# The tail of a Mamba scan reordered: the last chunk's tiles loaded within its loop, the gated residual added there, and the skip matmuls, the output projection and the statistics moved up

## The chip, the cores and the metric

The kernel runs on the 8 cores of one Trainium2 chip. Its time is the device time of the slowest core, in microseconds (us), the median of several executions. TensorE is called PE, VectorE DVE, ScalarE ACT, GpSimd POOL; SP is the engine that issues the DMAs. A clock is the share of PE's full speed (2.4 GHz) that the chip granted; 0.5 is 1.2 GHz.

## What is computed

The reference, cut to what matters for the change:

```
def reference(x (2, 2048, 256), ...):
    sa, ca, ga, sb, cb, gb = modulation(c)            # one row of each per sequence
    h = layernorm(x) * (1 + ca) + sa
    x = x + ga * mamba(h)                             # mamba(h) ends in  out + h
    h = layernorm(x) * (1 + cb) + sb
    x = x + gb * ffn(h)
    return x

def mamba(h):                                         # 512 inner channels, 64 states
    u, z = silu(conv(rmsnorm(h) @ W_in.T)), ...
    state = exp(delta * A) * state + delta * u * B    # a scan over the 2048 tokens
    y = sum_over_states(state * C) + u * D
    return (y * silu(z)) @ W_out.T + h                # the last h is the gated residual

def ffn(x):                                           # 8 experts, gated, per token
    n1 = layernorm(x);  rw = softmax(masked(cosine(n1, sim) - sigmoid(gates)))
    q, k, v = sum over experts of (n1 @ proj[e]) * rw[e]
    hs = x + attention_output(softmax(causal(q k.T)) v, rw)
    return hs + experts(layernorm(hs))
```

## The kernel before

Each sequence is worked on by four cores. All four run the whole scan of their sequence; the queries of the attention, the experts and the output rows are shared out among them (`own` picks a core's 128 rows out of each chunk of 512).

The 2048 tokens are `CH` = 4 chunks of 512. A chunk is a loop over the `NS` = 64 states, one state a step, 256 steps in all. In a step `k`, ACT makes `dBT` (L1283) and `dA` (L1294); PE transposes `dBT` tile by tile into one of `DR` = 3 banks `dBu` (L1001); DVE scans four tiles of 512 tokens (L1673) into one of five state buffers (`hst`, `hst`, `out_w`, `first_keys`, `first_values` by turns); POOL multiplies that state by the row of C in `cbc` (L1451, two states' rows per load of L660, two such buffers); and PE, `LAG` = 2 steps later, adds the product into `yT` (L1015). Work for the neighbouring chunks ("side work") is set into the steps by hand-written tables of step numbers (`FILL`, `KV_STEPS` and their like); it goes through bank `side`.

Of a finished chunk `c`, `load_back(c)` (L709 to L712) brings `u`, `z`, the modulated input `h` (transposed, `hb`, in the trace `hn`) and the rows of `x` back from DRAM: four DMAs on SP, 3 MB in all, counted by the semaphore `s_back`. For the chunks 0 to 2 this is issued at the third step of the next chunk. For the last chunk it is issued behind the loop. Before it issues, it waits for the logits of the chunk before it (unit "g", steps 28 and 29).

Behind the loop comes what this text calls the tail. Each engine has its own list, run strictly in that order, and semaphores tie them together:

- PE: `turn_y` (16 pairs of a transpose of `duT`, L910, and the skip product with `diag_d`, L912, for D), `early_scores(0)` and `(1)` (L1077, L1080: scores of the first own queries against the keys of earlier chunks), four `out_product` (L923 with `wo`, L926 with `hb` and `diag_ga`), `early_turn` and `early_values` (L1090, L1100) for 0 and 1, `early_scores(2)`, `turn_n` (L935), `kv_product` 0 (L972), `logits` (L946, L949), then the other `kv_product` units with `early_turn(2, ..)` and `early_values(2)` among them. A `kv_product` unit needs a bank that DVE's `combine` empties; there are seven.
- ACT: `keep_y` (L1240, copies `yT` to `duT`), `early_exp`, `keep_turned` (L1358), `keep_values` (L1362), the square roots (L162, L164), `keep_n` (L1247), `square_n` (L1256), and `gate_exp` (L1260) behind the last `keep_values`.
- DVE: `gate_y` (L1535), `early_bias(0)` and `(1)` (L1732 to L1735), `add_out` (L1541), the layernorm statistics (L230, L233, L157), `pick_x`, `norm_first`, `second_stats`, `norm_second` (L1595), `pick_h`, `early_bias(2)`, the gate (L1602 to L210), `gate_second` (L215 on, behind `gate_exp`), `pick_n`, and `combine` (L1645, L1647) for the units 0 to 17.

The attention over the last chunk and the experts follow.

## Time and profile before

| | us |
|---|---|
| median of 3 runs | 1769.3 (1767.3 to 1771.11) |
| the profiled execution, its own time | 1768.38 |
| its span, slowest core (5) | 1766.6 |
| spans of the other cores | 1742.0 to 1764.2 |
| busy on core 5: PE, DVE, ACT, POOL | 85%, 86%, 80%, 68% of the span |
| end of the loop's last product to the end of the q, k, v part (the tail), core 5 | 1568.8 to 1658.3 |

All rows below are of core 5 unless they name another. A row of the timeline gives the start, the duration, the engine, the line, the operation with its output and inputs, how many instructions it groups, and in brackets how long the engine had been idle and what released it. A weight load (PEld) runs beside PE's matmuls. A matmul of f32 operands shows as two instructions, a transpose as one.

### The profile page before, as it was taken

How to read it: one execution, taken by the hardware profiler on the slowest of the kernel's cores; microseconds unless marked ns; L12 is line 12 of the kernel's file. 1: busy time of each engine (PE TensorE's matmuls, PEld its weight loads, DVE VectorE, ACT ScalarE, POOL GpSimd, SP SyncE). 2: the span in 40 equal slices, each digit the busy share in tenths (PEclk: the TensorE clock that was granted, in tenths of full speed). 3: DMA queues.
4: the chain of work that ended last, by engine and by line, in shares of the span. 5: the costliest groups of instructions: out<-in, count | busy, mean ns of one | idle time of the engine just before them, and what ended most of it. 6: DMA issues, size and time to landing. Idle time of an engine off the chain costs nothing. (4 is left out here: it accounts for less than half of the span.)

```text
span 1766.6 us, 27891 instructions; the slowest of 8 cores (1742.0 to 1766.6 us)
## 1 busy us (share of the span) xinstructions
PE 1508.6 (85%) x10340; PEld 1275.3 (72%) x10340; DVE 1521.7 (86%) x2035; ACT 1422.0 (80%) x2317; POOL 1201.9 (68%) x469
## 2 busy tenths in 40 slices
PE   5779977977798788999898889899987989988988
PEld 3368766767686677788786768788876878876645
DVE  3299998989899999999999998999999999965643
ACT  2599999999898889999897998999988989932121
POOL 1079978889697787888787786798877878830000
PEclk8677898989999999999998998999989999998879
DMA  3325233223632324226643323246322112360400
GB/s 87 98 56 65 49 60 52 90 43 55 161 61 50 53 49 87 68 53 120 102 81 36 76 40 91 53 67 143 78 51 52 54 54 61 72 179 19 154 2 12
DMA packets 78902, 125.17 MB, mean 71 GB/s; under 512 B 5744, under 2 KB 38000, under 8 KB 77232
## 3 DMA queue, kind: packets, MB, share of 16 engines
q1 hardware_dynamic: 78768, 123.40, 34.1%
q8 instruction: 82, 1.34, 0.3%
q14 instruction: 52, 0.43, 0.1%
HBM read 109.23 MB, written 14.16 MB: 70 GB/s over the span
## 5 line engine op out<-in xcount | busy, mean ns | idle before, releaser
L1001 PE MATMUL dBu<-ident,dBT 128*128 128x128 f32 x4096 | 664.0, 287 | 168.5 <-ACT dBT L1283 50.5
L1001 PEld LDWEIGHTS dBu<-ident,dBT 128*128 128x128 f32 x4096 | 484.0, 146 | 313.1 <-DVE hst L1673 69.0
L1283 ACT ACTIVATE dBT<-duT,bT 128x512 f32<-128x512 f32 x1024 | 653.2, 710 | 41.3 <-PE dBu L1001 40.7
L1294 ACT ACTIVATE dA<-delta,a_neg 128x512 f32<-128x512 f32 x1024 | 652.6, 710 | 0.1
L1673 DVE TENSOR_TENSOR_SCAN hst<-dA,hlast,dBu 128x512 f32<-128x512 f32 x408 | 488.9, 1260 | 35.7 <-PE dBu L1001 20.0
L1451 POOL TENSOR_TENSOR hst<-hst,cbc 128x2048 f32<-128x2048 f32 x102 | 464.6, 4555 | 30.9 <-DVE mark L1759 23.2
L1673 DVE TENSOR_TENSOR_SCAN out_w<-dA,hlast,dBu 128x512 f32<-128x512 f32 x208 | 249.7, 1259 | 29.7 <-PE dBu L1001 22.9
L1015 PE MATMUL yT<-ident,hst 128*128 128x128 f32 x1632 | 252.7, 280 | 5.2 <-ACT duT L1240 4.1
L1673 DVE TENSOR_TENSOR_SCAN first_keys<-dA,hlast,dBu 128x512 f32<-128x512 f32 x204 | 245.9, 1261 | 12.0 <-PE dBu L1001 9.1
L1673 DVE TENSOR_TENSOR_SCAN first_values<-dA,hlast,dBu 128x512 f32<-128x512 f32 x204 | 245.0, 1260 | 6.4 <-ACT dA L1294 3.5
L1451 POOL TENSOR_TENSOR first_keys<-first_keys,cbc 128x2048 f32<-128x2048 f32 x51 | 232.2, 4554 | 23.5 <-DVE mark L1759 15.8
L1451 POOL TENSOR_TENSOR first_values<-first_values,cbc 128x2048 f32<-128x2048 f32 x51 | 232.3, 4554 | 16.2 <-DVE mark L1759 12.8
L1451 POOL TENSOR_TENSOR out_w<-out_w,cbc 128x2048 f32<-128x2048 f32 x51 | 232.1, 4550 | 14.6 <-DVE mark L1759 9.9
L1015 PEld LDWEIGHTS yT<-ident,hst 128*128 128x128 f32 x1632 | 198.4, 145 | 5.9 <-issue 4.5
L1015 PE MATMUL yT<-ident,out_w 128*128 128x128 f32 x832 | 129.7, 281 | 0.5 <-DVE out_w L1765 0.5
L1015 PE MATMUL yT<-ident,first_values 128*128 128x128 f32 x816 | 128.0, 281 | 0.5 <-ACT duT L1240 0.5
L1015 PE MATMUL yT<-ident,first_keys 128*128 128x128 f32 x816 | 126.8, 280 | 0.0
L972 PE MATMUL side<-wkv,n1T 128*128 128x256 f32 x408 | 104.7, 387 | 4.8 <-DVE acc L1647 3.6
L1015 PEld LDWEIGHTS yT<-ident,out_w 128*128 128x128 f32 x832 | 102.1, 146 | 0.7 <-DVE out_w L1765 0.7
L1015 PEld LDWEIGHTS yT<-ident,first_values 128*128 128x128 f32 x816 | 100.7, 147 | 0.7 <-issue 0.7
L1015 PEld LDWEIGHTS yT<-ident,first_keys 128*128 128x128 f32 x816 | 99.5, 145 | 0.0
L972 PEld LDWEIGHTS side<-wkv,n1T 128*128 128x128 f32 x408 | 71.9, 193 | 12.9 <-DVE acc L1647 4.2
(304 smaller groups left out, 1279.2 us busy)
## 6 DMA issues: line engine op xcount, KB each, us to landing
cbc<-c_dram SPq DMA_DIRECT2D x128, 512.0 KB, 7.0
wkv<-in_kv SPq DMA_DIRECT2D x32, 256.0 KB, 7.8
win<-in_WinT SPq DMA_DIRECT2D x8, 512.0 KB, 6.8
u_dram<-u SPq DMA_DIRECT2D x4, 1024.0 KB, 10.5
z_dram<-zs SPq DMA_DIRECT2D x4, 1024.0 KB, 11.6
xm<-u_dram SPq DMA_DIRECT2D x4, 1024.0 KB, 12.8
u<-z_dram SPq DMA_DIRECT2D x4, 1024.0 KB, 15.3
wkv<-in_q SPq DMA_DIRECT2D x16, 256.0 KB, 6.5
```

The lines of the kernel that those rows point to most:

```text
L972: last = nc.tensor.matmul(bank[:, e * width:(e + 1) * width], rows, w, start=(k == 0), stop=(k == KC - 1))
L1001: last = nc.tensor.transpose(dst, dBT[q][:, i, cols], ident[:])
L1015: last = nc.tensor.matmul(yT[:, i, m * P:(m + 1) * P], hst[k % HR][:, m, i * P:(i + 1) * P], ident[:], is_transpose=True, start=(n == 0 an ...
L1283: last = nc.scalar.activation(dBT[q][:, i, :], duT[c % 2][:, i, :], ACT.Copy, scale=bT[c % 2][:, i, n:n + 1])
L1294: nc.scalar.activation(dA[k % 2][:, m, :], delta[c % 2][:, m, :], ACT.Exp, scale=a_neg[:, m, n:n + 1]).then_inc(s_dA, 1)
L1451: nc.gpsimd.tensor_tensor(state, state, cbc[g % 2][:, w, :].unsqueeze(1).to_broadcast([P, ND, BANK]), ALU.mult).then_inc(s_hc, 1)
L1673: nc.vector.tensor_tensor_scan(hst[k % HR][:, m, :], dA[k % 2][:, m, :], dBu[at % DR][:], hlast[:, m, n:n + 1], ALU.mult, ALU.add).then_in ...
```

## The change

It has five parts.

1. `load_back(3)` is issued at step 30 of the last chunk (`BACK_LAST`), behind the load of `cbc` of that step and ahead of that for the steps 32 and 33, no longer behind the loop.
2. Units "hx" in the steps 34, 36, 37 and 38 of the last chunk: PE forms `hb` times `diag_ga` (`skip_h`, two matmuls each), and DVE adds each to `x1` one step later (`add_skip`, L1577 in the new code). `out_product` of the last chunk has only the products with `wo` left. POOL waits for DVE's mark of those steps.
3. In the tail PE runs all 16 products with `diag_d` ahead of its wait for `keep_y`, then the 16 transposes, then `out_product`, and only then `early_scores(0)` and `(1)`; `early_turn(1, ..)` and `early_values(1)` move behind the logits, and the `kv_product` unit between `early_turn(i, i)` and `early_values(i)` is gone from there.
4. DVE forms a tile's statistics right behind its `add_out`; `early_bias(0)` and `(1)` move behind them, the second of them behind `second_stats`.
5. ACT's list follows: the root of the first norm ahead of `early_exp(0)`; that of the second ahead of `early_exp(1)`; `keep_turned(1, ..)` and `keep_values(1)` behind the root of the gate.

```
@@ -43,6 +43,7 @@
+SKIP_STEPS, BACK_LAST = (34, 36, 37, 38), 30
 KV_STEPS = (39, 42, 44, 46, 48, 49, 51, 53, 55, 56, 61, 62, 63, 64, 65, 66, 71, 72)
@@ -228,6 +229,10 @@
                 done(nc.vector.bn_stats(bn[kind][:, i, :], src[:, i, :]))
+            close_stats(done, settle, key)
+
+        def close_stats(done, settle, key):
+            kind = key[0]
             settle()
@@ -609,6 +614,8 @@
                 step_of.pop(None, None)
+                step_of |= {("hx", CH - 1, i): (CH - 1) * NS + n for i, n in enumerate(SKIP_STEPS)}
+                skip_at = {k: key[2] for key, k in step_of.items() if key[0] == "hx"}
                 WHOLE = tuple(range(TPC))
@@ -630,7 +637,7 @@
                     pre = {STATS_X, *NORM_X, RMS, RMS_OUT, SCALE_X, *CONV, TIMES_U}
-                    return bool(c and n in post or c + 1 < CH and n in pre or k - 1 in kv_at)
+                    return bool(c and n in post or c + 1 < CH and n in pre or k - 1 in kv_at or k - 1 in skip_at)
@@ -768,6 +775,8 @@
                                     store_z(0)
+                            if n == BACK_LAST and not more:
+                                load_back(CH - 1)
                             if n == even(FILL["x"][-1] + 3) and more:
@@ -787,7 +796,6 @@
                         store_kv(store_kv_at[STEPS])
-                    load_back(CH - 1)
                     load_wkv(CH - 1, 0)
@@ -906,12 +914,29 @@
                         for i in parts:
-                            at = slice(i * P, (i + 1) * P)
-                            nc.tensor.matmul(bank[:, at], duT[c % 2][:, i, m * P:(m + 1) * P], ident[:],
-                                             is_transpose=True, start=(i == 0), stop=False)
-                            last = nc.tensor.matmul(bank[:, at], diag_d[:, m, :], ur[:, m, at],
-                                                    start=False, stop=(i == TPC - 1))
+                            skip_d(c, m, i)
+                            last = y_turned(c, m, i)
                         end(last, parts)
+
+                    def skip_d(c, m, i):
+                        at = slice(i * P, (i + 1) * P)
+                        return nc.tensor.matmul(bank_of(("y", c, m))[:, at], diag_d[:, m, :], ur[:, m, at],
+                                                start=(i == 0), stop=False)
+
+                    def y_turned(c, m, i):
+                        at = slice(i * P, (i + 1) * P)
+                        return nc.tensor.matmul(bank_of(("y", c, m))[:, at], duT[c % 2][:, i, m * P:(m + 1) * P], ident[:],
+                                                is_transpose=True, start=False, stop=(i == TPC - 1))
+
+                    def skip_h(c, i, parts=WHOLE):
+                        bank = begin(("hx", c, i), parts)
+                        if parts[0] == 0:
+                            pe.wait_ge(s_back, 64 * (c + 1))
+                        for k in range(KC) if parts[-1] == TPC - 1 else ():
+                            last = nc.tensor.matmul(bank[:, k * P:(k + 1) * P], hb[:, k, i * P:(i + 1) * P], diag_ga[:, k, :],
+                                                    start=(k == 0), stop=(k == KC - 1))
+                            if k == KC - 1:
+                                end(last, parts)
@@ -920,8 +945,9 @@
                         for m in parts:
-                            last = nc.tensor.matmul(bank[:, 0:C], yg[:, m, at], wo[:, m, :], start=(m == 0), stop=False)
-                            if m >= ND - KC:
+                            last = nc.tensor.matmul(bank[:, 0:C], yg[:, m, at], wo[:, m, :], start=(m == 0),
+                                                    stop=(c == CH - 1 and m == ND - 1))
+                            if m >= ND - KC and c < CH - 1:
                                 k = m - (ND - KC)
@@ -1043,6 +1069,8 @@
                             turn_q(turn_q_at[c * NS + n])
+                        if c * NS + n in skip_at:
+                            skip_h(c, skip_at[c * NS + n], parts)
                         if c + 1 < CH:
@@ -1131,15 +1159,20 @@
                     for m in range(ND):
-                        turn_y(c, m)
+                        open_unit(("y", c, m))
+                        for i in range(TPC):
+                            skip_d(c, m, i)
+                    pe.wait_ge(s_keep, CH)
+                    for m in range(ND):
+                        for i in range(TPC):
+                            last = y_turned(c, m, i)
+                        last.then_inc(filled, 1)
+                    for i in range(TPC):
+                        out_product(c, i)
                     early_scores(0)
                     early_scores(1)
-                    for i in range(TPC):
-                        out_product(c, i)
-                    for i in range(2):
-                        for n in range(i + 1):
-                            early_turn(i, n)
-                        early_values(i)
+                    early_turn(0, 0)
+                    early_values(0)
                     for i in range(2, EARLY):
@@ -1148,13 +1181,11 @@
                     at = 1
-                    for i in range(2, EARLY):
+                    for i in range(1, EARLY):
                         for n in range(i + 1):
...
                             early_turn(i, n)
-                        kv_product(c, at)
-                        at += 1
                         early_values(i)
@@ -1402,22 +1433,19 @@
                     keep_y(c)
+                    root_table(act, ("n1", c))
                     early_exp(0)
+                    keep_turned(0, 0)
+                    keep_values(0)
+                    root_table(act, ("n2", c))
                     early_exp(1)
-                    keep_turned(0, 0)
-                    root_table(act, ("n1", c))
-                    keep_values(0)
-                    for n in range(2):
-                        keep_turned(1, n)
-                    keep_values(1)
-                    root_table(act, ("n2", c))
                     for k in range(KC):
...
                     root_table(act, ("g", c))
-                    for i in range(2, EARLY):
+                    for i in range(1, EARLY):
                         for n in range(i + 1):
@@ -1537,6 +1565,14 @@
                         key = ("o", c, i)
+                        wait_filled(dve, key)
+                        nc.vector.tensor_tensor(x1[:, i, :], bank_of(key)[:, 0:C], x1[:, i, :], ALU.add
+                                                ).then_inc(is_emptied(key), 1)
+
+                    def add_skip(c, i):
+                        key = ("hx", c, i)
+                        if i == 0:
+                            dve.wait_ge(s_back, 64 * (c + 1))
                         wait_filled(dve, key)
@@ -1702,6 +1738,8 @@
                                 gate_second(c - 1)
+                        if c * NS + n - 1 in skip_at:
+                            add_skip(c, skip_at[c * NS + n - 1])
                         if c * NS + n - 1 in kv_at:
@@ -1767,14 +1805,16 @@
                         gate_y(c, m)
-                    early_bias(0)
-                    early_bias(1)
                     for i in range(TPC):
                         add_out(c, i)
-                    first_stats(c)
+                        wait_emptied(dve, ("o", c, i))
+                        done(nc.vector.bn_stats(bn["n1"][:, i, :], x1[:, i, :]))
+                    close_stats(done, settle, ("n1", c))
+                    early_bias(0)
                     pick_x(c)
...
                     second_stats(c)
+                    early_bias(1)
                     norm_second(c)
```

PE, from the last products of the loop to the transposes of the normalised rows. Before (`duT` is what `keep_y` wrote, `xm` is `u`, `hn` is `hb`, `x` in L935 is the normalised tile):

```order
L1015 MATMUL yT<-ident,out_w 128x128 x16
L910 MATMUL dBu<-ident,duT 128x128
L912 MATMUL dBu<-xm,diag_d 128x128
...
L1077 MATMUL yT<-first_keys,qT 128x512 x2
L1080 MATMUL yT<-cmask_b,ident_b 128x512
L923 MATMUL dBu<-wo,u 128x256 x3
L926 MATMUL dBu<-diag_ga,hn 128x128
...
L1090 MATMUL yT<-ident,hst 128x128 x8
L1100 MATMUL yT<-dBT,first_values 128x128 x8
L1077 MATMUL yT<-first_keys,qT 128x512 x3
L1080 MATMUL yT<-cmask_b,ident_b 128x512
L935 MATMUL dBu<-ident,x 128x128 x8
```

And with the change:

```order
L1041 MATMUL yT<-ident,out_w 128x128 x16
L923 MATMUL dBu<-xm,diag_d 128x128 x12
L923 MATMUL side<-xm,diag_d 128x128 x4
L928 MATMUL dBu<-ident,duT 128x128 x12
L928 MATMUL side<-ident,duT 128x128 x4
L948 MATMUL dBu<-wo,u 128x256 x12
L948 MATMUL side<-wo,u 128x256 x4
...
L1118 MATMUL yT<-ident,hst 128x128 x4
L1128 MATMUL yT<-dBT,first_values 128x128 x4
L1105 MATMUL yT<-first_keys,qT 128x512 x3
L1108 MATMUL yT<-cmask_b,ident_b 128x512
L961 MATMUL dBu<-ident,x 128x128 x8
```

The products with `diag_d` stand ahead of the transposes of `duT`, the projection ahead of all early scores, and one `early_turn` and one `early_values` are left between the projection and `turn_n`.

PE again, from the first `kv_product` behind the logits to the eighth unit (bank `side`). Before:

```order
L972 MATMUL dBu<-wkv,n1T 128x256 x4
L1090 MATMUL yT<-ident,hst 128x128 x4
L972 MATMUL dBu<-wkv,n1T 128x256 x4
L1090 MATMUL yT<-ident,hst 128x128 x4
L972 MATMUL yT<-wkv,n1T 128x256 x4
L1090 MATMUL yT<-ident,hst 128x128 x4
L972 MATMUL yT<-wkv,n1T 128x256 x4
L1100 MATMUL yT<-dBT,first_values 128x128 x12
L972 MATMUL yT<-wkv,n1T 128x256 x8
L972 MATMUL side<-wkv,n1T 128x256 x4
```

And with the change:

```order
L1118 MATMUL yT<-ident,hst 128x128 x4
L998 MATMUL dBu<-wkv,n1T 128x256 x4
L1118 MATMUL yT<-ident,hst 128x128 x4
L1128 MATMUL yT<-dBT,first_values 128x128 x8
L998 MATMUL yT<-wkv,n1T 128x256 x4
...
L1118 MATMUL yT<-ident,hst 128x128 x4
L998 MATMUL yT<-wkv,n1T 128x256 x4
L1118 MATMUL yT<-ident,hst 128x128 x4
L1128 MATMUL yT<-dBT,first_values 128x128 x12
L998 MATMUL yT<-wkv,n1T 128x256 x4
L998 MATMUL side<-wkv,n1T 128x256 x4
```

Ahead of the last `early_values` (x12) there stood four units of `kv_product` and three turns behind the logits; there now stand five units, five turns and the `early_values` of x8. The one unit between the last turn and that `early_values` is gone.

ACT, from the root of the gate to `gate_exp`. Before:

```order
L162 ACTIVATE root<-root_arg 128x4
L164 ACTIVATE root<-root 128x4
L1358 ACTIVATE dBT<-yT 128x512 x3
L1362 ACTIVATE first_values<-yT 128x128
L1260 ACTIVATE g_l<-g_l 128x32
```

And with the change:

```order
L163 ACTIVATE root<-root_arg 128x4
L165 ACTIVATE root<-root 128x4
L1389 ACTIVATE dBT<-yT 128x512 x2
L1393 ACTIVATE first_values<-yT 128x128
L1389 ACTIVATE dBT<-yT 128x512 x3
L1393 ACTIVATE first_values<-yT 128x128
L1291 ACTIVATE g_l<-g_l 128x32
```

Two copies of turned weights and one of values have come to stand ahead of `gate_exp`, whose place behind the last `keep_values` is the old one.

## Rows read from the trace of the kernel before

**Rows 1.** The cores: span and mean granted clock.

```profile
core 1: 1764.2 us, clock 0.936
core 5: 1766.6 us, clock 0.934
```

**Rows 2.** Timeline of DVE in the last chunk, a step without side work.

```profile
1396.67 4.77 DVE L1673 TENSOR_TENSOR_SCAN first_keys<-dA,hlast,dBu 128x512 f32<-128x512 f32 x4
```

**Rows 3.** Timeline behind the loop, as far as the gated y.

```profile
1568.84 2.06 ACT L1240 ACTIVATE duT<-yT 128x512 f32<-128x512 f32 x4 [7.57 <-PE yT L1015]
...
1572.53 0.45 PE L910 MATMUL dBu<-ident,duT 128*128 128x128 f32 x1 [3.73 <-DMA x<-in_x]
...
1576.19 0.27 PE L910 MATMUL dBu<-ident,duT 128*128 128x128 f32 x1
...
1576.30 0.39 PE L912 MATMUL dBu<-xm,diag_d 128*128 128x128 f32 x2
...
1576.53 0.27 PE L910 MATMUL dBu<-ident,duT 128*128 128x128 f32 x1
...
1579.38 0.69 DVE L1535 TENSOR_TENSOR u<-u,side 128x512 f32<-128x512 f32 x1 [0.64 <-PE side L912]
```

**Rows 4.** Timeline of the output projection and the first statistics.

```profile
1582.19 1.46 PE L923 MATMUL dBu<-wo,u 128*128 128x256 f32 x6
...
1591.09 0.42 DVE L1541 TENSOR_TENSOR x<-side,x 128x256 f32<-128x256 f32 x1 [1.75 <-PE side L926]
...
1591.64 1.41 DVE L230 BATCH_NORM_STATS2 bn_n<-x 128x6 f32<-128x256 f32 x4
```

**Rows 5.** Timeline: one row maximum of `early_bias`, and `turn_n`.

```profile
1580.46 0.69 DVE L1732 TENSOR_REDUCE part_max<-yT 128x1 f32<-128x512 f32 x1 [0.39 <-PE yT L1080]
...
1604.32 1.06 PE L935 MATMUL dBu<-ident,x 128*128 128x128 f32 x8 [2.12 <-DVE x L1595]
```

**Rows 6.** Windows: length, busy time of PE, PEld, DVE, ACT, POOL, clock, DMA.

```profile
1604.30:1613.90 9.60, 8.39 (x49) 7.59 (x50) 3.88 (x10) 4.62 (x9) 0.00 (x0) 0.77 0.04 14
1613.90:1628.00 14.10, 14.10 (x70) 12.34 (x71) 4.73 (x26) 2.41 (x7) 0.00 (x0) 0.80 0.13 39
```

**Rows 7.** Timeline from early values and logits to the combined units.

```profile
1597.38 2.02 PE L1100 MATMUL yT<-dBT,first_values 128*128 128x128 f32 x16 [0.84 <-ACT dBT L1358]
...
1612.82 0.99 PE L949 MATMUL dBu<-ones,hn 128*128 128x1 f32 x4
...
1627.79 0.28 ACT L1362 ACTIVATE first_values<-yT 128x128 f32<-128x128 f32 x1 [3.75 <-PE yT L1100]
...
1628.22 0.19 DVE L215 TENSOR_TENSOR g_l<-g_l,g_mask 128x32 f32<-128x32 f32 x1 [8.26 <-ACT g_l L1260]
...
1633.04 1.99 PE L972 MATMUL side<-wkv,n1T 128*128 128x256 f32 x8 [1.83 <-DVE acc L1647]
...
1640.05 7.07 PE L972 MATMUL yT<-wkv,n1T 128*128 128x256 f32 x32
```

**Rows 8.** Timeline of DVE where chunk 2's `add_out` runs within the loop.

```profile
1283.44 0.40 DVE L1541 TENSOR_TENSOR x<-side,x 128x256 f32<-128x256 f32 x1
1283.77 1.27 DVE L1673 TENSOR_TENSOR_SCAN first_values<-dA,hlast,dBu 128x512 f32<-128x512 f32 x1
```

**Rows 9.** Last chunk: end of the logits; POOL's product of state 32.

```profile
1379.89 0.58 PE L949 MATMUL side<-ones,hn 128*128 128x1 f32 x4
...
1392.21 4.56 POOL L1451 TENSOR_TENSOR hst<-hst,cbc 128x2048 f32<-128x2048 f32 x1 [0.19 <-DVE hst L1673]
```

**Rows 10.** `load_back`: first issue for chunk 3, first issue for chunk 2.

```profile
1557.35 0.57 SPq L709 DMA_DIRECT2D xm<-u_dram  x1
...
1208.27 0.57 SPq L709 DMA_DIRECT2D xm<-u_dram  x1
```

**Rows 11.** The load of `cbc` that was issued behind that for chunk 2.

```profile
L660 SPq DMA_DIRECT2D cbc<-c_dram x1: 371/371/371, 1218.6 to 1218.6; - x1
...
DMA to landing us min/median/max: 12.8/12.8/12.8
```

## The prediction, made before the changed kernel ran

> **What bounds the kernel now.** I read the spans of the cores first, since the slowest sets the time: core 5 with 1766.6 us, core 1 is 2.4 us behind it [rows 1]. What changes on core 5 is what counts, as long as it moves by less than core 1 does. The profiled execution took 1768.4 us, 0.9 less than the median of the runs; the sum is made against 1768.4 and the 0.9 is added at the end.
>
> The timeline of the loop comes next. DVE's four scans of a step take 4.77 us and follow each other without a gap [rows 2]: in the loop DVE is the bound, and what is added to DVE there is paid in full. Behind the loop nothing of that holds. There the timeline shows a chain from engine to engine: `keep_y` ends at 1570.90 (call this E), PE's first pair waits for the rows of `x` until 1572.53, the fourth `gate_y` ends at 1580.07 [rows 3], the last `add_out` at 1591.5 [rows 4], `turn_n` starts at 1604.3 [rows 5], the logits end at 1613.8, DVE has its gate ready at 1620.0 (1628.22 less its wait of 8.26) and then waits for `gate_exp`, which ACT runs behind its last `keep_values`, which waited for PE's early values; PE in turn waits at 1633.04 for DVE to empty a bank [rows 7]. So two things set the tail: how soon the logits are there, and how soon ACT gets to `gate_exp`. From there on both run one unit after another whatever came before.
>
> **The change part by part.**
>
> *The head of the tail.* A transpose of the pair takes 0.11 us and the product with `diag_d` 0.23 [rows 3]. The 16 products now start when the loop's last products end (1568.8, the start of `keep_y`), take 3.6 us, and so end 1.5 us past E; four transposes (0.4) fill the first bank, and DVE's four products of 0.69 follow: `gate_y` is done at E + 4.8 in place of E + 9.2. Gain 4.4, of which some 2.9 are core 5's own: the DMA wait and half a clock behind it. The scores that PE put ahead of the projection held it from 1580.07 to 1582.19 [rows 3, 4]: gain 2.1. The two `hb` products of each of four tiles, 128 x 128 like that with `diag_d` and priced as that one: 8 x 0.22 = 1.8. Statistics of three tiles come beside the projection, 3 x 0.35 [rows 4]: 1.05. Together 9.3 us earlier at the first root.
>
> *The norms.* `early_bias(0)` and `(1)` lay under the projection; now they stand in DVE's chain. Three row maxima of 0.69 [rows 5] and, by estimate, 0.3 us for each pair of small operations give 2.7; about 0.5 of it falls where DVE waits for ACT's root anyway. That is 2.2 lost. The last two score products of `early_scores(2)` go to banks that `early_exp(1)` has to read, and that now comes behind `early_bias(1)`: I take 0.6 for it (bounds 0 and 1.4, two maxima). `turn_n` is 9.3 - 2.2 - 0.6 = 6.5 earlier.
>
> *The clock to the logits.* PE had waited 2.1 us ahead of `turn_n` [rows 5], and in the window behind, up to the logits' end, the granted clock is 0.77 [rows 6]: 23% of 9.6 us, 2.2 us. With two early units fewer ahead of it PE is idle for some 6 us before `early_scores(2)`. I keep the 2.2 and add 1.0 for scores and `turn_n` at half the clock (bounds 0 and 2.8). The logits end 5.5 us earlier, near 1608.3. On this the Trainium skill, page "TensorE: Matmul & The Clock Gate", Part 1 (the HAM clock gate), has a rule against such a term: "For modeling, the ramp penalty is <1% of a typical kernel span; don't fit to a specific cold count." By it the sum below would go without the 1.0 and the 0.1 that follows, 1.1 lower; the rows of this case show the cost right at the place, so I keep it.
>
> *Behind the logits.* Here it is given back. `gate_exp` stays behind the last `keep_values`, and ahead of that PE now has one unit more, 1.77 (7.07 / 4), two turns of four transposes, 0.9, and `early_values(1)`, 1.8 (2.02 less the overlap of its first part), and both `early_values` now wait for ACT's copy of the last turn with no unit in between, 0.84 and a little, 0.9 each [rows 7]: 6.2 in all. The gate of DVE takes 6 us from the logits and is no cover for that: it was ready 8.3 us before `gate_exp` already. So 5.5 - 6.2 = -0.7. The half clock behind the logits (0.80 over 14.1 us, [rows 6]) stays. The unit that was done early gains nothing, for the seven banks are full either way: PE's 1.8 us ahead of the eighth unit becomes 3.6. I add 0.1 for the clock there. Tail: **+0.8 us**.
>
> *The loop.* Four `add_skip` at 0.33 each (start to start, [rows 8]): **+1.3**. The eight PE products they need (1.8 us over four steps) lie in PE's slack, and the fourth falls into a step whose successor has a unit.
>
> *The DMAs.* SP must wait for the logits of step 29, 1380.5, before it issues the four; POOL needs the rows of `cbc` for state 32 at 1392.21 [rows 9], and they come behind 3 MB on the same queue. Behind the loop the rows of `x`, the last of the four, were there 15.2 us after the first issue [rows 3, 10]. With 2 us for the half MB behind it (the same rate), the rows of C would land at 1397.7, 5.5 late. What that costs is less. PE has given DVE the products for step 34 when it comes to add state 32, so DVE scans on until 1401.4 [rows 2]; PE then needs 1.3 us, so POOL may end at 1400.1 in place of 1396.8: 3.3 us are free. Cost 5.5 - 3.3 = **+2.1**. The lower bound is 0: with a quarter more rate the landing is some 3 us sooner and within the free 3.3. The upper is from chunk 2: there the load of `cbc` issued at 1218.6 landed 12.8 us later, 23.2 us after the first issue of `load_back` [rows 10, 11]; from 1380.5 that is 1403.7, 11.5 late, cost 8.2. I take the value near the low end since the stretch behind the loop, with 3 MB and nothing ahead, is the nearer one. The Trainium skill, page "DMA: Bandwidth & Descriptors", section "Queues, rings and completion order", says that on each DMA engine "descriptors are consumed in ring order"; it would set the half MB wholly behind the 3 MB, as taken here, and forbids the hope that it slips through.
>
> **The sum.** +0.8 + 1.3 + 2.1 = +4.2: 1772.6 for such an execution, **1773.5** as a median. Core 1 had waited only 0.2 us for the DMA and would lose 2.7 more than core 5; its 2.4 less makes them end about together.
>
> **The rivals.** A measurement of this kernel can tell 0.2%, 3.5 us.
>
> A, as forecast: +2.5 to +6, 1772 to 1775.5. Chance 0.42, about two thirds of it above the 3.5.
>
> B, the loads are no burden: `cbc` lands in time, +2.1 falls away, +2.1 is left, 1771.4. For it: the load is spread over the cores' different moments and POOL has its slack. Against it: the count of 15 us. Chance 0.20, no change.
>
> C, faster. The half clock at the logits and behind them goes (2.2 + 2.8 + the 1.0 I added = 6.0), since the projection and the scores now follow each other in one piece, and PE comes to the logits sooner after it. Then 4.2 - 6.0 = -1.8, 1767.5, which is no change; where the loads are in time also, -3.9, 1765.4, which is faster. It decides if the window from the logits to `gate_exp` shows a clock over 0.95. Against it: PE's idle stretch ahead of the logits grows. Chance 0.19, 0.13 of it for the faster version, which also stands for tail terms that I have put too dear.
>
> D, slower: `cbc` for state 32 lands as in chunk 2, 11.5 us late; POOL, PE and DVE stop. +8.2 in place of +2.1: +10.3, 1779.6. It decides once the landing is 3.3 us late, and every us from there is a us of the time. Chance 0.13.
>
> E, the clock in the tail: the six idle us ahead of `early_scores(2)` and the wait of 3.6 ahead of the eighth unit each cost the high bound, 1.8 more at the first, up to 1.6 more at the second: +7.6, 1777. Chance 0.06.
>
> **How the numbers follow.** Slower: two thirds of A, D and E, 0.47. Same: the rest of A, B and the rest of C, 0.40. Faster: 0.13. The range reaches from C's 1765 to D's 1780 and leaves out a tail at either side.
>
> **What would show it.** Right: on the slowest core the logits end 4 to 7 us earlier relative to `keep_y`, and `gate_exp` less than 2 us from its old distance of 57; DVE's wait ahead of L215 has grown to 14 or so; POOL waits 4 to 7 us for `cbc` once in the last chunk. Wrong: if POOL does not wait there; if DVE's wait ahead of `gate_exp` has not grown; if PE's clock between logits and `gate_exp` is near 1; or if the slowest core is another by more than 2 us.

## The result: slower by 0.55%, and the profile after

The changed kernel takes 1778.1 us as the median of 9 runs (the kernel before, beside it, 1768.8). The ratio is 1.0055, 95% interval 1.0034 to 1.0077: slower by 6 to 14 us, 9.7 in the middle. Single runs in which one die ran at a clearly lower clock are left out of the ratio.

The profiled execution took 1777.0 us; core 5 is the slowest again. The cores [rows 1]:

```profile
core 1: 1771.6 us, clock 0.943
core 5: 1775.0 us, clock 0.944
```

The loop, core 5. First POOL's timeline from state 31 to state 36 [rows 9], then SP's of the load [rows 10], then the load of `cbc` for state 32 and its landing [rows 11]:

```profile
1390.31 4.56 POOL L1479 TENSOR_TENSOR hst<-hst,cbc 128x2048 f32<-128x2048 f32 x1 [0.17 <-DVE hst L1709]
1399.49 4.53 POOL L1479 TENSOR_TENSOR hst<-hst,cbc 128x2048 f32<-128x2048 f32 x1 [4.62 <-DMA cbc<-c_dram]
...
1413.01 4.56 POOL L1479 TENSOR_TENSOR first_values<-first_values,cbc 128x2048 f32<-128x2048 f32 x1
1420.04 4.53 POOL L1479 TENSOR_TENSOR hst<-hst,cbc 128x2048 f32<-128x2048 f32 x1 [2.47 <-DVE mark L1797]
```

```profile
1383.45 0.57 SPq L716 DMA_DIRECT2D xm<-u_dram  x1
...
L667 SPq DMA_DIRECT2D cbc<-c_dram x1: 1224/1224/1224, 1386.8 to 1386.8; - x1
...
DMA to landing us min/median/max: 12.6/12.6/12.6
```

The row of C for state 32 landed 16.0 us after the load's first issue; POOL waited 4.6 us for it, where before it started 4.75 us after its product of state 31 and had no such wait. Now the tail, core 5, the timeline [rows 3 to 5, 7]:

```profile
1576.32 2.07 ACT L1271 ACTIVATE duT<-yT 128x512 f32<-128x512 f32 x4 [7.57 <-PE yT L1041]
...
1582.13 0.68 DVE L1563 TENSOR_TENSOR u<-u,side 128x512 f32<-128x512 f32 x1
1582.95 5.42 PE L948 MATMUL dBu<-wo,u 128*128 128x256 f32 x24 [1.35 <-DVE u L1563]
...
1590.13 0.42 DVE L1569 TENSOR_TENSOR x<-side,x 128x256 f32<-128x256 f32 x1 [0.84 <-PE side L948]
...
1603.02 3.78 PE L1105 MATMUL yT<-first_keys,qT 128*128 128x512 f32 x4 [6.06 <-ACT hst L1382]
...
1607.02 1.11 PE L961 MATMUL dBu<-ident,x 128*128 128x128 f32 x8
...
1614.36 0.99 PE L975 MATMUL dBu<-ones,hn 128*128 128x1 f32 x4
...
1632.74 2.92 PE L1128 MATMUL yT<-dBT,first_values 128*128 128x128 f32 x24 [0.84 <-ACT dBT L1389]
1635.70 0.28 ACT L1393 ACTIVATE first_values<-yT 128x128 f32<-128x128 f32 x1 [3.10 <-PE yT L1128]
...
1636.13 0.19 DVE L216 TENSOR_TENSOR g_l<-g_l,g_mask 128x32 f32<-128x32 f32 x1 [14.61 <-ACT g_l L1291]
...
1640.96 3.47 PE L998 MATMUL side<-wkv,n1T 128*128 128x256 f32 x8 [2.94 <-DVE acc L1683]
...
1649.65 7.07 PE L998 MATMUL yT<-wkv,n1T 128*128 128x256 f32 x32
...
1663.65 2.02 PE L998 MATMUL dBu<-wkv,n1o 128*128 128x128 f32 x16 [3.41 <-DMA wkv<-in_q]
```

And the windows from `turn_n` to the logits, from there to `gate_exp`, and around the eighth unit [rows 6]; the clock is the third number from the end:

```profile
1607.00:1615.40 8.40, 7.20 (x50) 6.76 (x49) 1.22 (x5) 4.52 (x9) 0.00 (x0) 0.91 0.04 13
1615.40:1636.00 20.60, 18.58 (x100) 15.97 (x100) 4.78 (x26) 3.99 (x10) 0.00 (x0) 0.87 0.08 26
1639.00:1645.00 6.00, 4.04 (x11) 3.28 (x12) 5.75 (x14) 0.00 (x0) 0.00 (x0) 0.72 0.00 0
```

What is to be seen: everything up to the logits came earlier relative to the end of `keep_y`, DVE's wait ahead of L216 grew from 8.3 to 14.6 us, and PE's wait ahead of the eighth unit from 1.8 to 2.9, with that unit at half the clock behind it (3.47 us for the 1.99 of before, [rows 7]).

One pair of executions differs by more than its change: the slowest of eight cores shifts by several us in stretches that no edit touches. So I read each profile on all eight cores in stages, from start to start of named instructions, and compare the means. "31 to 62" runs from POOL's product of state 31 of the last chunk to that of state 62; the tail's columns are us behind the end of `keep_y`, "gate copy" is the start of DVE's copy of the logits (L1602 before), "q" is the start of `keep_q`, the last instruction of the q, k, v part; "sum" adds 31 to 62, 62 to the end of `keep_y` and q.

```
                    31 to 62  gate_y end  turn_n  gate copy  gate_exp   q     sum   ratio (95% interval)
before               172.7       8.0      32.7      42.1       55.4    85.7  269.4
changed              177.5       4.4      28.5      37.0       57.2    88.0  276.6  1.0055 (1.0034 to 1.0077)
e1_tail_only         172.5       7.1      33.0      41.4       61.3    93.2  276.8  1.0055 (1.0016 to 1.0094)
e2_load_only         176.2       7.5      32.0      40.2       53.6    84.2  271.5  1.0018 (0.9986 to 1.0049)
e3_gate_early        177.9       4.4      28.4      37.0       47.1    84.4  273.4  1.0013 (0.9985 to 1.0040)
e4_split_load        173.6       4.4      28.6      37.0       57.5    88.3  273.0  1.0044 (1.0012 to 1.0076)
e5_both              173.6       4.4      28.6      37.0       47.3    84.4  269.0  1.0010 (0.9992 to 1.0028)
e6_before_gate       172.6       7.4      31.9      40.9       48.0    81.2  264.9  0.9988 (0.9967 to 1.0009)
e7_norm_block        177.1       4.4      27.0      35.1       47.8    78.3  266.5  0.9982 (0.9967 to 0.9997)
e8_all               173.6       4.4      27.0      35.3       42.3    77.2  261.8  0.9972 (0.9948 to 0.9995)
e9_load_at_40        172.5       6.9      31.2      39.9       53.3    84.0  267.5  0.9984 (0.9961 to 1.0008)
```

Of the sum's +7.2 for the change, 4.8 arose in the loop and 2.4 in the tail. Behind `keep_q` nothing is lost: from there to the end the cores took 106.1 us on the mean before and 106.2 after. The ratios follow the sums, but each is only sure to 3 to 7 us. The spans of all eight cores, averaged over the runs that count in a ratio, say the same: less those of the kernel before in the same series, e1 is at +8.6 us, e2 +4.4, e3 +5.0, e4 +7.3, e5 +2.0, e6 -4.5, e7 -2.4, e8 -6.1, e9 -2.5. Each is within 2.5 us of its sum's difference but e4, whose sum says +3.6.

The mean of the tail before hides a spread. From `turn_n` to the gate copy the granted clock was 1.00 on the cores 0, 2, 3 and 7, 0.77 on 5 and 6, and about 0.55 on 1 and 4; in the changed kernel it is 0.86 to 0.91 on all eight. Windows of this stretch before, on core 0 and then on core 1:

```profile
1593.80:1601.50 7.70, 6.51 (x50) 6.04 (x49) 3.26 (x8) 4.62 (x9) 0.00 (x0) 1.00 0.05 17
```

```profile
1598.30:1611.00 12.70, 11.47 (x49) 10.59 (x50) 3.84 (x9) 4.62 (x9) 0.00 (x0) 0.56 0.03 10
```

So the clock in this stretch alone makes a difference of about 1 us in the mean (9.4 us before, 8.5 in the changed kernel). The head differs too, as PE waits for the load on some cores and not on others: `gate_y` ended 6.5 to 10.1 us behind `keep_y` before. What an edit behind the gate copy is worth is read from there on.

### The profile page after: what moved, and what is told of

Read it like the earlier page. It is cut to its first block and busy times, and to the rows that moved or that the text cites. A ratio compares the mean times of both kernels' runs of the same rounds, so it can differ in the third digit from the quotient of the medians.

```text
span 1775.0 us, 27897 instructions; the slowest of 8 cores (1758.7 to 1775.0 us)
## 1 busy us (share of the span) xinstructions
PE 1502.9 (85%) x10340; PEld 1271.1 (72%) x10340; DVE 1523.5 (86%) x2040; ACT 1425.5 (80%) x2317; POOL 1201.1 (68%) x469
## 5 line engine op out<-in xcount | busy, mean ns | idle before, releaser
L998 PE MATMUL side<-wkv,n1T 128*128 128x256 f32 x408 | 104.4, 387 | 6.9 <-DVE acc L1683 4.7
L998 PEld LDWEIGHTS side<-wkv,n1T 128*128 128x128 f32 x408 | 72.0, 192 | 15.4 <-DVE acc L1683 5.3
```

What stands on the lines that cost most here:

```text
L998: last = nc.tensor.matmul(bank[:, e * width:(e + 1) * width], rows, w, start=(k == 0), stop=(k == KC - 1))
```

## The experiments

**e1_tail_only.** The change without its loop part:

```
-                            if n == BACK_LAST and not more:
-                                load_back(CH - 1)
...
+                    load_back(CH - 1)
                     load_wkv(CH - 1, 0)
```

and no "hx" units, so `out_product` of the last chunk has its `hb` products again. PE's wait for the load stands ahead of the products with `diag_d`.

> The tail of the changed kernel alone: load_back(3) is again issued behind the loop, the hb products are again in out_product, no add_skip. Theory (late rows of C and the adds cost the loop 4.7 us, the tail's order costs little): from POOL's product of state 31 to that of state 62 all cores are back at the 172.3 to 173.1 us of before, the tail from keep_y to gate_exp takes 2 to 5 us more than in the changed kernel on cores that wait for the DMA (projection 1.8 longer, wait for x), 57.5 to 62, and the time is +2 to +6 us against before. Rival (the loop loses for another reason than the load and the adds): the loop stays 4 us longer and the time is +7 or more.

31 to 62 is 172.5 us on the mean, the value of before: nothing in the loop is lost without the load and the adds. `gate_exp` at 61.3 is in the range that I gave, but the time is not: q is at 93.2, 7.5 us later than before, and the ratio's middle is 9.7 us, not 2 to 6. The load behind the loop now holds up PE ahead of all the D products. Timeline of PE on core 1, where the loop's last products had ended at 1571.5:

```profile
1575.20 5.46 PE L921 MATMUL dBu<-xm,diag_d 128*128 128x128 f32 x24 [3.71 <-issue]
```

The rows of `x` landed at 1575.11 there. Those 12 products took 5.46 us and 2.84 in the changed kernel, half the clock behind the wait. The end of `gate_y` spreads from 4.6 to 11.3 us over the cores. But four cores (2, 4, 5 and 7) had their rows in time, `gate_y` at 4.6 to 5.2, and even there q is at 89.7 to 91.4. What the order costs stands mostly behind the logits: from the gate copy to `gate_exp` it is 19.9 us, as in the changed kernel (20.2), for 13.3 before. So the tail's order, without the early load, loses as much as the whole change does.

**e2_load_only.** The kernel before with the load at step 30:

```
+                            if n == 30 and not more:
+                                load_back(CH - 1)
...
-                    load_back(CH - 1)
```

> The kernel before with one edit: load_back(3) is issued at step 30 of the last chunk. Theory (the load makes the rows of C late by 2 to 8 us, and nearly all of it is a loss of the loop): POOL waits once for cbc at state 32, state 31 to 62 takes 2.5 to 6.5 us more than the 172.3 to 173.1 of before, mean +3.5; in the tail the cores that waited for x gain up to 2.9; sum +1 to +3 us against before. Rival (three of the late us are free, only the four adds and their marks cost the loop): state 31 to 62 within 1.5 us of before, and the time is 0 to -3.

31 to 62 rose by 3.5 us in the mean (1.2 to 7.5 by core), as the theory said; POOL's step from state 31 to 32 took 9.0 us in place of 4.75, so it was 4.2 late and only 0.7 of that was free. The rival is out, and with it my count of the free time. POOL and DVE of core 5, timeline:

```profile
1378.43 4.53 POOL L1452 TENSOR_TENSOR hst<-hst,cbc 128x2048 f32<-128x2048 f32 x1 [4.90 <-DMA cbc<-c_dram]
...
1391.95 4.55 POOL L1452 TENSOR_TENSOR first_values<-first_values,cbc 128x2048 f32<-128x2048 f32 x1
1398.97 4.52 POOL L1452 TENSOR_TENSOR hst<-hst,cbc 128x2048 f32<-128x2048 f32 x1 [2.47 <-DVE mark L1760]
```

```profile
1394.32 2.21 DVE L171 TENSOR_TENSOR root_step<-root 128x4 f32<-128x4 f32 x1
1396.56 0.16 DVE L172 SCALAR_TENSOR_TENSOR root_step<-root_step,root_arg 128x4 f32<-128x4 f32 x1
```

The first small operation of DVE's gate, on 128 x 4 numbers, lasts 2.21 us, until 1396.53; POOL's late product ends at 1396.50. Before, it lasted 0.14. More on it below.

**e3_gate_early.** The changed kernel, and on ACT:

```
                     for i in range(1, EARLY):
                         for n in range(i + 1):
                             keep_turned(i, n)
                         keep_values(i)
-                    gate_exp(c)
+                        if i == 1:
+                            gate_exp(c)
```

> The changed kernel with gate_exp moved on ACT from behind keep_values(2) to behind keep_values(1). Theory (what is lost behind the logits is the wait of gate_exp behind ACT's list): gate_exp comes 9 to 10 us earlier (47 to 48 us behind keep_y, not 57.5), PE no longer waits 2.9 us ahead of the eighth unit nor runs it at half the clock, and the end of the q part is 4 to 6 us earlier; time -4 to -6 against the changed kernel, about +4 against before. Rival (the half clock from PE's idle stretches sets the tail, gate_exp is not what is waited for): less than 2 us.

`gate_exp` came at 47.1, q at 84.4, 3.6 us earlier, a little under the theory's range of 4 to 6, far over the rival's. PE no longer waited for a bank: the eighth unit followed without a gap at 1629.34, 1.89 us long. What is left at the end is the wait for the last weights, which did not shrink (timeline of PE, core 5):

```profile
1650.15 3.62 PE L998 MATMUL dBu<-wkv,n1o 128*128 128x128 f32 x16 [3.33 <-DMA wkv<-in_q]
```

**e4_split_load.** The changed kernel, with `hb` and the rows of `x` at step 30 under a semaphore of their own, `u` at 34, `z` at 38:

```
                             if n == BACK_LAST and not more:
                                 load_back(CH - 1)          # now hb and x alone
+                            if n == BACK_LAST + 4 and not more:
+                                load_ur(CH - 1)
+                            if n == BACK_LAST + 8 and not more:
+                                load_zr(CH - 1)
```

> The changed kernel with the load of the last chunk in three parts: hb and the rows of x (1 MB) at step 30, u (1 MB) at step 34, z (1 MB) at step 38. Theory (3 MB ahead of 0.5 MB make the rows of C late): the landing of cbc for state 32 comes 1 MB behind, in time; state 31 to 62 takes 173.5 to 175 (before 172.6, changed 177.5 in the mean), the adds' 1.3 and a little; time -2.5 to -4 against the changed kernel. Rival (the adds, the marks and the crowded step cost it): less than 1 us.

POOL's step to state 32 is 4.75 us on every core, 31 to 62 is 173.6. The late rows cost 3.9 us of the loop and the four adds 0.9. The tail is that of the changed kernel to 0.3 us. By the ratio I can't show the 3.6 us: 1.0044 against 1.0055. In its profiled execution, 10 us longer than that of the changed kernel, the excess stands behind the stages: the cores 6 and 7 took 115.8 and 120.5 us from `keep_q` to the end, the others 103.5 to 105.4, with a clock of 0.78 and 0.77 from 1675 to 1780 us for 0.90 to 0.93. Whether its other runs lost there too is not known.

**e5_both.** The edits of e3 and e4 together.

> Split load and early gate_exp together, in the changed kernel. Theory (the two losses are separate and add): state 31 to 62 at 173.6 us in the mean (changed 177.5), gate_exp at 47.2 us and the q part ready at 84.6 us behind keep_y (changed 57.4 and 88.2), 7.5 us less than the changed kernel, and within 2 us of the kernel before. Rival (one of the two only moves a wait): the sum is less than 5 us.

They add: 269.0, 7.6 us below the changed kernel in the sum, 1.0010 by the ratio, whose interval (0.9992 to 1.0028) lies wholly below that of the changed kernel (1.0034 to 1.0077). So the two losses together are shown in the time as well. What the split alone gives is not: e3 and e5 differ by it and stand at 1.0013 and 1.0010. The 3.9 us of the late rows rest on the stages, where they show on all eight cores.

**e6_before_gate.** The kernel before, and on ACT:

```
                     for i in range(2, EARLY):
                         for n in range(i + 1):
                             keep_turned(i, n)
+                            if n == 1:
+                                gate_exp(c)
                         keep_values(i)
-                    gate_exp(c)
```

> The kernel before with gate_exp moved on ACT to behind keep_turned(2, 1), ahead of the last turn. Theory (in the kernel before too the tail waits for gate_exp, but by less, since less stands ahead of it): gate_exp 5 to 7 us earlier than the 55.4 of the mean, the q part ready 1 to 2.5 us earlier than 85.7; time -1 to -3. Rival (only the change made gate_exp the bound): within 0.5 us at the end of the q part.

`gate_exp` at 48.0 (from 55.4) and q at 81.2, 4.4 us earlier, more than expected. Of that 1.2 was there at the gate copy already (40.9 for 42.1), ahead of what the edit moves: it is the spread of the head and of the clock told above. From the gate copy to q it is 3.2 us. So `gate_exp` was the bound in the kernel before already.

**e7_norm_block.** The changed kernel with the early block of query 1 in the stretch of the norms:

```
                     early_bias(0)
+                    early_bias(1)
                     pick_x(c)
...
                     second_stats(c)
-                    early_bias(1)
```

and `early_exp(1)`, `early_turn(1, ..)`, `keep_turned(1, ..)`, `early_values(1)`, `keep_values(1)` ahead of the root of the second norm and of `early_scores(2)`; behind the logits the order is that of before less one unit.

> The changed kernel with early_bias(1), early_exp(1), early_turn(1, ..) and early_values(1) back in the stretch of the norms, ahead of early_scores(2), where PE stands idle for 6 us; the kv_product units and turns behind the logits as in the kernel before, less one unit; gate_exp still behind keep_values(2). Theory (4.5 us of PE work and two copies moved behind the logits are the loss there): turn_n and the logits as in the changed kernel within 1 us (28.7, 37.2), gate_exp at 50 to 53 us in place of 57.4, the q part ready 3 to 5 us earlier than 88.2. Rival (early_bias(1) ahead of the norms delays the logits by as much as is won): logits 1.5 to 3 us later and under 2 us in all.

Both sides of the logits gain: `turn_n` 1.5 and the logits 1.9 us earlier, `gate_exp` 9.5, q 9.7 earlier than in the changed kernel, twice what I expected. I had counted the moved work (3.5 us with a copy) but one unit too few: two units, 3.5 us, left the path to `gate_exp`, and with the logits' 1.9 that is 8.9 of the 9.5. The rival, bias ahead of the norms as a delay, is out.

**e8_all.** The edits of e4 and e7, and that of e6 on ACT.

> Split load, the early block in the stretch of the norms, and gate_exp behind keep_turned(2, 1): the three edits that the readings call for. Theory (losses separate): state 31 to 62 at 173.6, gate_exp at 43 to 46 us, the q part ready at 80 to 82 us behind keep_y (before 85.7), so -3 to -4.5 us against the kernel before and -8 to -10 against the changed one: ratio near 0.998. Rival (behind the logits PE and DVE bound the tail, not the order): the q part not under 84.

q at 77.2, even under the range, and the best of all: 0.9972, interval 0.9948 to 0.9995. DVE now waits for `gate_exp` hardly at all (core 5):

```profile
1604.52 0.19 DVE L216 TENSOR_TENSOR g_l<-g_l,g_mask 128x32 f32<-128x32 f32 x1 [0.81 <-ACT g_l L1311]
```

**e9_load_at_40.** The kernel of e2 with one number changed:

```
-                            if n == 30 and not more:
+                            if n == 40 and not more:
```

> The kernel before with load_back(3) issued at step 40 of the last chunk, not at step 30: the rows of C that can be late are those of state 42, and behind it DVE has only combine to do beside its scans, which reads a bank of PSUM; at step 30 the next side work of DVE was the gate at step 36, whose small operations have both inputs in SBUF, and whose first one lasted until POOL's late product ended (2.2 us in place of 0.14). Theory (POOL being late by up to 3.3 us is free, and the rest was lost because DVE's operation waited for POOL): POOL waits for cbc at state 42 by 1 to 5 us, no operation of DVE is drawn out, and state 31 to 62 takes 172.6 to 174 us, mean below 173.5 (before 172.7, load at 30: 176.2). Rival (a late POOL costs all but 0.7 us wherever it happens): the excess of state 31 to 62 is the wait less 0.7 to 1.7, 1 to 3.5 us in the mean.

It can't decide, since its premise failed: nothing was late. SP issued the load at 1424.3, not behind the logits but at its step, and the next load of `cbc` 12.5 us later; it landed in 5.9. So whether a late POOL is free where DVE has no operation of two SBUF inputs stays open. As a change it is the plain one: the loop pays nothing (172.5), the cores have their tiles when the tail starts, and q is 1.7 earlier. `turn_n` is 1.5 earlier, as the edit lets it, and 0.7 more at the gate copy comes with the clock, of which some is lost behind it. The ratio is 0.9984 (0.9961 to 1.0008), no change that is sure.

## Why the prediction was right, and where its steps missed

The time, 1778.1, is in the range, and slower was the side with the larger chance. The forecast of 1773.5 was 4.6 too low, and 1778.1 lies above A's own band, which ended at 1775.5. A had the right parts; on core 5 31 to 62 was to be 3.4 longer and was 4.6, and q was to be 0.8 later and was 2.6. That the range held the time owes something to luck, as it reached up to D, whose price for the late rows did not come.

**Right: the late rows of C.** Forecast: landing 17.2 us after the first issue and 5.5 us late. Measured on core 5: 16.0 and 4.4, on the mean of the cores 4.8. The rows behind the loop [rows 3, 10] were the nearer ones; chunk 2's 23.2 us was not reached on core 5, though core 3 was 8.1 late. The kernel keeps its loads in the order of their issue here: C's rows always came behind the 3 MB. The Trainium skill, page "DMA: Bandwidth & Descriptors", section "Queues, rings and completion order", has them consumed in that order, and the trace agrees: the five loads landed as they were issued, C's rows 3.2 us behind those of `x` (1399.45 and 1396.2).

**Wrong in size: "3.3 us are free".** The cost was 4.8 (loop) - 0.9 (adds) = 3.9 in place of 2.1. PE's and DVE's start of state 35 bear the count out: DVE stood 1.09 us, and was 1.2 late where 4.4 - 3.3 gives 1.1. But POOL had then still not caught up, since its products of 4.5 us follow each other and a step is 4.7, and DVE met it. At state 36 the gate's side work begins, DVE of core 5, timeline:

```profile
1405.37 4.79 DVE L1709 TENSOR_TENSOR_SCAN first_values<-dA,hlast,dBu 128x512 f32<-128x512 f32 x4 [1.09 <-PE dBu L1027]
...
1415.12 2.47 DVE L172 TENSOR_TENSOR root_step<-root 128x4 f32<-128x4 f32 x1
1417.62 0.16 DVE L173 SCALAR_TENSOR_TENSOR root_step<-root_step,root_arg 128x4 f32<-128x4 f32 x1
```

L172 lasts until 1417.59, POOL's product of `first_values` until 1417.57. In the kernel before, DVE reached this place as POOL's product ended, and the operation took 0.14; it did so too in e4, where POOL is on time (0.13 or 0.14 on all cores). It was drawn out on all eight cores of the changed kernel and of e2, by 0.7 to 2.7 us, each time to 0.02 or 0.03 us past the end of a product of POOL. So all that was left of POOL's lateness at that place passed to DVE: of 4.8 us on the mean 3.9. Only 0.9 was free, in part because POOL had made good 0.5 us by then (core 5). The Trainium skill, page "SBUF — State Buffer", section "Who interferes with whom", states the rule: an operation of two SBUF inputs on VectorE and one of GpSimd that reads SBUF exclude each other, and the second to issue waits for the whole of the first. The trace agrees, with 2.47 us in place of 0.14. This I should have counted: the marks that POOL waits for at just these steps hold its product back until DVE's side work is done, and that keeps the two apart only while POOL is not behind.

**Right: the adds**, 0.9 for a forecast of 1.3. Why it is 0.4 less is not shown.

**The head of the tail: right.** `gate_y` ends at 4.4 (forecast 4.8), the last `add_out` at 12.2 on core 5 against 20.6: 8.4, with 1.05 for the statistics behind it 9.5 in all, where 9.3 was forecast.

**The norms and the clock: two misses that cancel.** `turn_n` was to be 6.5 earlier on core 5; it was 4.8 (28.6 against 33.4). PE stood 6.06 us until ACT had read the bank at 1603.0, ran the scores at half the clock, and `turn_n` came 3.0 us behind DVE's last normalised tile (1604.05). Of these 3.0 the half clock is 2.1: from L1105 at 1603.02 to `turn_n` at 1607.02 it is 4.0 us, and the same products and the one of `cmask_b` took 1.9 before, from here to L923 at 1582.19 [rows 4]:

```profile
1580.26 1.88 PE L1077 MATMUL yT<-first_keys,qT 128*128 128x512 f32 x4
```

I had put 1.0 on that. The rest, 0.9, is the wait for `early_exp(1)`, for which I had 0.6. e7, which takes this wait away, moves `turn_n` by 1.5 in the mean. The clock from `turn_n` to the logits went the other way: 0.91 in place of the 0.77 that I had kept. PE came into this stretch straight from 3.8 us of scores, where it had stood 2.1 us before; that this is why the clock was higher is likely but not shown. The logits came 6.0 us earlier for a forecast of 5.5. Here I had read one core alone: 0.77 was the value of the cores 5 and 6, and on 1 and 4, at 0.55, the change gained what I had not counted. So core 1, which was to lose 2.7 us more than core 5, lost less: its span grew by 7.4 us and core 5's by 8.4, and q came 2.5 earlier on it. And the fixed order to the gate copy is even on all cores now, 36.9 to 37.0 us, for 38.7 to 44.2 before.

**Right: what is given back.** 6.2 was forecast behind the logits, 6.4 measured (57.5 - 37.0 less 57.1 - 43.0); e3, e6 and e7 each show that `gate_exp` is what is waited for. Past it I had +0.1 and it was more: q on core 5 is 2.6 later for a forecast of +0.8. PE's wait was 2.9 (forecast 3.6), but the unit behind it and the next cost 1.7 more with the half clock (8.7 us to L998 at 1649.65, for 7.0 before), and the wait for the last weights grew from 2.05 to 3.41 us. Rival E had up to 1.6 for this place, and it came in full. Why the last weights came later is not shown. The Trainium skill, page "TensorE: Matmul & The Clock Gate", Part 1, would have left such terms out; in a time of 1777 us they are under 1% indeed, but they are a good part of a difference of 7.

**The rivals.** B is out: C's rows were late on all eight cores, by 1.6 to 8.1 us. C is out: the clock of the window is 0.87, and `gate_exp` no earlier. D had the right mechanism at too high a price, 8.2 for 3.9. E came true at the eighth unit. At its first place the scores did lose 2.1 us at half the clock, but the stretch behind them gave back 1.2 (8.4 us for 9.6).

**Open.** The stages give +7.2 us and the ratio +9.7 (6 to 13.6); that is no contradiction, but the rest is not assigned. The mean of the cores at state 31, ahead of every moved instruction, is 1379.2 us before and 1384.1 in the changed kernel; it lies between 1379.2 and 1385.3 in these profiles, and why it moves was not found. Whether the late POOL would be free without DVE's blocked operation was not shown.

## What to carry to other kernels

When work ahead of a join is shortened, read what else the joined engine runs first: here ACT's list held `gate_exp` 8 us after its input was ready, and moving that one line (e6) brought some 3 us, where the reordering of three engines cost 2.4 in the tail. A large load put early into a loop belongs where the small loads behind it have slack: 3 MB at step 30, some 3 us ahead of the next small load, cost 3.5 us; at step 40, 12.5 us ahead of it, nothing. Slack that an engine seems to have is only free if nothing between here and its recovery needs what the late engine still holds.

## What the runs showed that I had not expected

A DVE operation on 128 x 4 numbers was drawn out from 0.14 to 2.47 us by a POOL product that ran on beside it, to within 0.03 us of that product's end, and so on every core; scans of 128 x 512 and an add with one input in PSUM (L1577, 0.39 us at 1410.09 beside POOL's product of 1408.50) were not. And of two kernels whose tails agree stage by stage to 0.3 us (the changed kernel and e4), the profiled executions still differ by 10 us, which is why the stages, more than the times, carry the conclusions here.
